# Graph network layers: 128 edges in a tile instead of 126, and row statistics taken two rows at a time

## The chip, the cores and the metric

The kernel runs on one core of one Trainium2 chip. The metric is the device time of one execution in microseconds (us): 1418.37 us before the change, the median of three runs (1418.36 to 1418.48). Engines are written as in the profile: PE is TensorE, PEld its weight load, DVE is VectorE, ACT is ScalarE, POOL is GpSimd, SP is SyncE, which only issues DMAs here.

## The reference

There are 50000 nodes with 128 features (`x`) and 25000 edges, sorted by destination. Two graph layers follow each other, each with a residual and a layer norm over the 128 features:

```
deg       = max(number of edges into a node, 1);  norm = deg ** -0.5
agg       = segment_sum(x[src] * norm[src], dst) * norm
x         = layernorm(x + tanh(agg @ W.T + b))
msg_in    = concat(x[src], x[dst], edge_attr)                  # 128 + 128 + 64
messages  = (silu(msg_in @ w1 + b1) @ w2 + b2) * sigmoid(msg_in @ wg + bg)
agg       = segment_sum(messages, dst) / deg
x         = layernorm(x + silu(concat(x, agg) @ wu + bu))
```

layernorm is `(x - mean) / sqrt(var + 1e-5)`. Most nodes have no edge into them. Their `agg` is zero, so both layers can be worked out for them from their own row alone.

## The kernel before

**Tiles and groups.** The edges lie in tiles of K = 126 edges, in 128 columns: the two spare columns repeat the keys (the destination) of the first and of the last edge of the tile. GT = 4 tiles make a group, and the number of groups is rounded up to an even one, G = 50. Nodes come in pairs of groups of 512 rows: 49 pairs, each with PT = 8 rows of 128 features per partition.

**Three stages.** (1) Preparation: keys, run ends, counts and a table with one entry per node. Meanwhile POOL gathers `x[src]` for all edges, one indirect DMA per tile (L1214, recorded as L1204), and SP writes the rows to memory (`store_h`). (2) Stage B, the first layer for edges and both layers for all nodes as if they had no edge. It is a loop over steps `s`; from `s` = E0 = 9 each step also handles one group of edges. (3) Stage C/D, the second layer for edges, one group per step, software-pipelined over all engines; the rows are scattered into the output by POOL (L1251).

**What orders stage B.** Each engine runs its own instruction list in a fixed order. POOL issues 8 gathers per group: four of the node table (`tabs`) and four of `x[dst]` (`bxd`). It may be at most NTAB = 4 groups ahead of DVE's `edge_weights` (L462 to L467), which signals with L466. DVE's list per step (`step_b`, L543 to L578) is: the small arithmetic that turns statistics into scale and shift for the step's rows (`norm_batch_b`, with `inv_sqrt`), and between its dependent links, one per slot, other work through `beside`: four `carry_b` (L493), which wait for PE's `sums_b` (L908), one `residual_b` (L499), one `first_sum` (L403) on 8 rows and their eight statistics `first_stat` (L409). Then come four `statistic_b` (L504) of the edges, `edge_weights`, `select_b` (L476), and for the pair started two steps earlier `second_sum` (L416) with eight `second_stat` (L421). ACT applies scale and shift row by row (L703, L725, L731) once DVE has signalled `shift_b` (L541).

A pair is started by a schedule (L177 to L186): 64 units per step before E0, 57 of 64 after it, none in the last steps. So 11 pairs are started before the first edge step, and 38 after it.

**Statistics.** `bn_stats` reads a row of numbers and writes six: count, mean and sum of squared deviations of the elements at even places, and the same three of those at odd places. Before the change one instruction reads one row of 128 features; L518 to L524 join the halves of every row into mean and variance. In stage C/D the same is done by `stats` (L588) and `sums` (L593), in batches of two groups.

Of the kernel before, what the change touches and what calls it, by code (L numbers as in the profile page):

```python
# [18 lines left out]
def gnn_kernel(nc, x, src, dst, edge_t, W, b, w1, b1, w2, b2, wg, bg, wu, bu, out):  # L19
# [4 lines left out]
    K = P - 2  # L24
    GT = 4
    T_REAL = -(-E // K)
    T = -(-T_REAL // (2 * GT)) * 2 * GT
# [34 lines left out]
    with ctx:  # L62
# [41 lines left out]
        half_edge = sb("half_edge", [P, 1])  # L104
# [14 lines left out]
        tab_i = sb("tab_i", [P, HI], I32)  # L119
# [52 lines left out]
        st_b = sb("st_b", [P, NC, 6])  # L172
        tmp_b = sb("tmp_b", [P, 4, NC])
# [41 lines left out]
        class Norm:  # L215
            def __init__(self, name, n):
                self.st = sb(name + "_st", [P, n, 6])
                self.tmp = sb(name + "_tmp", [P, 4, n])
                self.mean, self.var, self.mhalf = (sb(name + t, [P, n]) for t in ("_mean", "_var", "_mhalf"))
# [8 lines left out]
        NBATCH = G // 2  # L228
# [12 lines left out]
        block = ctx.enter_context(nc.Block())  # L241

# [23 lines left out]
        def _(v):  # L266
# [24 lines left out]
            nc.vector.tensor_copy(key[:, :, K:K + 1], key[:, :, 0:1])  # L291
            link(nc.vector.tensor_copy(key[:, :, K + 1:P], key[:, :, K - 1:K]))
# [69 lines left out]
            nc.vector.memset(rows[:, QD, :, K:P], 0.5)  # L362
# [12 lines left out]
            nc.vector.tensor_tensor(cols[:, QB, :], cols[:, QB, :], valid[:, :], ALU.mult)  # L375
            link(nc.vector.tensor_scalar(half_edge[:, :], node_i[:, 0:1], float(K), 0.5, ALU.is_lt, ALU.mult))
            link(nc.vector.scalar_tensor_tensor(weight1[:, :], weight1[:, :], half_edge[:, 0:1], valid[:, :], ALU.mult, ALU.mult))
# [40 lines left out]
            def second_stat(k, at, t):  # L418
                if t == 0:
                    v.wait_ge(sN["z2"], k + 1)  # L420
                ins = nc.vector.bn_stats(st_b[:, SECOND + at * PT + t, :], nh[k % NH][:, t, :])  # L421
                if t == PT - 1:
# [3 lines left out]
            def first_two(i):  # L426
                if i in (0, 10):
                    first_sum(i // 10)
                elif i < 20:
                    for t in range(PT):  # L430
                        if t == (i % 10) - 1:
                            first_stat(i // 10, i // 10, t)
# [855 lines left out]
```

## Time and profile before

| | |
|---|---|
| median of three runs | 1418.37 us |
| profiled execution, its own time | 1416.62 us |
| span of its core (first to last instruction) | 1414.9 us |
| DVE busy | 1124.3 us, 79%, 4820 instructions |
| POOL busy | 1035.0 us, 73%, 1011 instructions |
| PE busy | 970.5 us, 69%, 5915 matmuls |
| ACT busy | 715.6 us, 51%, 1633 instructions |
| mean granted TensorE clock | 0.814 of full |

The profile is one execution. Busy is the time in which an engine has at least one instruction under way; issuing a DMA, semaphores and registers do not count. A share over the whole span mixes the stages, which have different limits, so the rows below are taken stage by stage. In a list of instructions in order of time the columns are start, duration, engine, line, operation, output<-input, shape; durations of neighbours can overlap, so what an instruction costs its engine is the distance from its start to the next start.

### The profile page before, as it was taken

How to read it: one execution, taken by the hardware profiler on the slowest of the kernel's cores; microseconds unless marked ns; L12 is line 12 of the kernel's file. 1: busy time of each engine (PE TensorE's matmuls, PEld its weight loads, DVE VectorE, ACT ScalarE, POOL GpSimd, SP SyncE). 2: the span in 40 equal slices, each digit the busy share in tenths (PEclk: the TensorE clock that was granted, in tenths of full speed). 3: DMA queues.
4: the chain of work that ended last, by engine and by line, in shares of the span. 5: the costliest groups of instructions: out<-in, count | busy, mean ns of one | idle time of the engine just before them, and what ended most of it. 6: DMA issues, size and time to landing. Idle time of an engine off the chain costs nothing. (4 is left out here: it accounts for less than half of the span.)

```text
span 1414.9 us, 22141 instructions
## 1 busy us (share of the span) xinstructions
PE 970.5 (69%) x5915; PEld 779.6 (55%) x5915; DVE 1124.3 (79%) x4820; ACT 715.6 (51%) x1633; POOL 1035.0 (73%) x1011
## 2 busy tenths in 40 slices
PE   4474421457655656666656435999999999999991
PEld 1121421456645645655545334787878878787870
DVE  9999723789999999999999662777777787778772
ACT  0000542768978988969969521234343434343341
POOL 6777777777777777777777746367777777777745
PEclk8566665667878777778868656999999999999995
DMA  5533367777778778787887726455554545454520
GB/s 139 147 103 102 100 183 235 216 242 231 235 243 252 229 240 253 235 258 232 248 255 205 198 52 181 129 155 167 155 168 153 174 149 178 149 175 152 166 73 30
DMA packets 224170, 254.34 MB, mean 180 GB/s; under 512 B 33314, under 2 KB 138623, under 8 KB 224046
## 3 DMA queue, kind: packets, MB, share of 16 engines
q1 hardware_dynamic: 192046, 203.24, 46.2%
q0 software_dynamic: 32000, 49.69, 12.8%
q8 instruction: 48, 0.79, 0.2%
q14 instruction: 76, 0.62, 0.1%
HBM read 164.59 MB, written 91.23 MB: 181 GB/s over the span
## 5 line engine op out<-in xcount | busy, mean ns | idle before, releaser
L1204 POOL DMA_INDIRECT room<-in_x_dram,idx_dst x200 | 219.6, 1098 | 61.0 <-issue 60.6
L1204 POOL DMA_INDIRECT room<-x_tab,idx_x x200 | 192.2, 961 | 97.7 <-issue 59.1
L1204 POOL DMA_INDIRECT tabs<-node_tab,idx_src x200 | 218.0, 1090 | 61.0 <-issue 58.8
L1251 POOL DMA_INDIRECT out_dram<-room,idx_out x200 | 198.9, 995 | 86.3 <-issue 60.2
L703 ACT ACTIVATE room<-room,shift_b,rstd_b 128x128 f32<-128x128 f32 x392 | 155.9, 482 | 200.1 <-DVE shift_b L541 200.0
L1204 POOL DMA_INDIRECT room<-in_x_dram,idx_src x200 | 203.7, 1019 | 68.4 <-issue 60.7
L815 PE MATMUL bank<-ident,room 128*128 128x128 f32 x800 | 146.0, 338 | 120.0 <-ACT room L703 91.1
L908 PE MATMUL bank<-room 128*128 128x128 f32 x400 | 85.4, 381 | 180.4 <-issue 174.3
L815 PEld LDWEIGHTS bank<-ident,room 128*128 128x128 f32 x800 | 122.2, 178 | 129.7 <-ACT room L703 92.7
L908 PEld LDWEIGHTS bank<-room 128*128 128x128 f32 x400 | 73.6, 275 | 189.6 <-issue 184.6
L725 ACT ACTIVATE room<-room,shift_b,rstd_b 128x128 f32<-128x128 f32 x392 | 155.6, 485 | 0.0
L633 DVE SCALAR_TENSOR_TENSOR room<-room,bank 128x128 f32<-128x128 f32 x200 | 69.5, 347 | 97.1 <-PE bank L980 87.6
L889 PEld LDWEIGHTS bank<-wux,room 128*128 128x128 f32 x784 | 131.5, 237 | 7.0
L889 PE MATMUL bank<-wux,room 128*128 128x128 f32 x784 | 127.2, 316 | 0.0
L868 PE MATMUL bank<-bias,onesb 128*128 128x512 bf16 x198 | 88.9, 449 | 47.4 <-DVE room L493 29.8
L409 DVE BATCH_NORM_STATS2 st_b<-room 128x6 f32<-128x128 f32 x392 | 109.2, 284 | 0.0
L403 DVE TENSOR_TENSOR room<-room,plain_h 128x1024 f32<-128x1024 f32 x49 | 59.6, 1217 | 51.4 <-DMA room<-in_x_dram 51.4
L773 ACT ACTIVATE room<-bank,b1c 128x512 f32<-128x512 f32 x50 | 34.4, 687 | 109.9 <-PE bank L953 109.9
L820 PE MATMUL bank<-hot_hi,hot_lo 126*128 126x391 f16 x200 | 64.2, 466 | 35.8 <-DVE hot_hi L316 35.7
L493 DVE SCALAR_TENSOR_TENSOR room<-room,bank 128x128 f32<-128x128 f32 x200 | 69.0, 345 | 19.7 <-PE bank L908 19.1
L731 ACT ACTIVATE room<-room,shift_b,rstd_b 128x128 f32<-128x128 f32 x200 | 81.9, 483 | 5.2 <-DVE shift_b L541 5.1
L793 ACT ACTIVATE room<-room,shift_d,rstd_d 128x128 f32<-128x128 f32 x200 | 81.6, 482 | 2.3 <-DVE shift_d L675 2.3
(216 smaller groups left out, 2565.1 us busy)
## 6 DMA issues: line engine op xcount, KB each, us to landing
x_tab<-room SPq DMA_DIRECT2D x147, 256.0 KB, 5.6
room<-key_rows SPq DMA_DIRECT2D x100, 256.0 KB, 5.8
room<-first_rows SPq DMA_DIRECT2D x100, 256.0 KB, 6.0
room<-in_x_dram SPq DMA_DIRECT2D x97, 256.0 KB, 4.4
out_dram<-room SPq DMA_DIRECT2D x97, 256.0 KB, 2.9
src_feat<-room SPq DMA_DIRECT2D x50, 256.0 KB, 2.4
room<-src_feat SPq DMA_DIRECT2D x50, 256.0 KB, 6.4
room<-x_tab SPq DMA_DIRECT2D x50, 256.0 KB, 2.8
```

The source lines that it names most:

```text
L409: ins = nc.vector.bn_stats(st_b[:, FIRST + at * PT + t, :], nx[k % NX][:, t, :])
L633: nc.vector.scalar_tensor_tensor(daT[:, u, t * P:(t + 1) * P], dind[:, g % CKEY, t * P:(t + 1) * P], before_it, bank[6][:, t * P:(t + 1) * ...
L703: ins = nc.scalar.activation(nx[k % NX][:, t, :], nx[k % NX][:, t, :], ACT.Identity, bias=shift_b[q][:, c:c + 1], scale=rstd_b[q][:, c:c + 1])
L725: ins = nc.scalar.activation(nh[k % NH][:, t, :], nh[k % NH][:, t, :], ACT.Identity, bias=shift_b[q][:, c:c + 1], scale=rstd_b[q][:, c:c + 1])
L731: ins = nc.scalar.activation(bxd[:, g % NXD, t, :], bxd[:, g % NXD, t, :], ACT.Identity, bias=shift_b[q][:, t:t + 1], scale=rstd_b[q][:, t ...
L793: ins = nc.scalar.activation(dout[:, g % NOUT, t, :], dz[:, g % NZ, t, :], ACT.Identity, bias=shift_d[b % 2][:, at + t:at + t + 1], scale= ...
L815: return nc.tensor.transpose(dest, src_, ident[0:parts, 0:parts])
L868: return mm(dest, onesb[:, :], bias3[:, n, :].unsqueeze(1).to_broadcast([P, GT, D]), start=True, stop=False)
L889: ins = mm(bank[2 + w][:, tile_at(t)], nx1T[:, h % NT, tile_at(t)], wux[:, :], start=False, stop=t == GT - 1)
L908: ins = mm(bank[4 + 2 * (g % 2)][:, tile_at(t)], bxs[:, g % NXS, t, :], bS[:, g % 2, t, :], start=t == 0, stop=t == GT - 1)
L1204: nc.gpsimd.indirect_dma_start(dest, None, table, bass.IndirectOffsetOnAxis(ap=idx[:, at:at + 1], axis=0)).then_inc(s_done, 16)
L1251: nc.gpsimd.indirect_dma_start(out[:, :], bass.IndirectOffsetOnAxis(ap=idx_out[:, at:at + 1], axis=0), dout[:, g % NOUT, t, :], None, boun ...
```

## The change

It has two parts.

First, K becomes 128. The spare columns and what handled them go away (two copies of keys, a fill, a mask of one half per edge, three instructions in the node table). 25000 edges then need 196 tiles, and the number of groups is no longer rounded up to an even one: G = 49. The last batch of statistics in stage C/D covers one group. The schedule of the node pairs goes from 57 to 58 units.

Second, one `bn_stats` takes two rows. A new helper `row_stats` hands it the two rows interleaved, so that even places hold row `t` and odd places row `t + 1`: the instruction reads 256 elements and alternates between two addresses that lie 128 elements (512 bytes) apart. Its six results are then the finished statistics of two rows, and the instructions that joined halves go away. What is left is one for the variance and one for the negative mean; the rest is `inv_sqrt` as before.

```diff
-    K = P - 2
+    K = P
...
-    T = -(-T_REAL // (2 * GT)) * 2 * GT
+    T = -(-T_REAL // GT) * GT
...
-            rate = 64 if s_ < E0 else 0 if s_ >= G + E0 - 4 else 57
+            rate = 64 if s_ < E0 else 0 if s_ >= G + E0 - 4 else 58
...
+        def row_stats(dest, at, z, t):
+            return nc.vector.bn_stats(dest[:, at + t:at + t + 2, :].rearrange("p t c -> p (t c)"), z[:, t:t + 2, :].rearrange("p t d -> p d t"))
...
-                ins = nc.vector.bn_stats(st_b[:, FIRST + at * PT + t, :], nx[k % NX][:, t, :])
-                if t == PT - 1:
+                ins = row_stats(st_b, FIRST + at * PT, nx[k % NX], t)
+                if t == PT - 2:
...
-                nc.vector.tensor_tensor(tmp[:, 0, lo:hi], st[:, :, 1], st[:, :, 4], ALU.add)
-                nc.vector.tensor_tensor(tmp[:, 1, lo:hi], st[:, :, 1], st[:, :, 4], ALU.subtract)
-                chain.link(nc.vector.tensor_tensor(tmp[:, 2, lo:hi], st[:, :, 2], st[:, :, 5], ALU.add), beside, 0)
-                nc.vector.tensor_scalar(mean_b[:, lo:hi], tmp[:, 0, lo:hi], 0.5, None, ALU.mult)
-                chain.link(nc.vector.scalar_tensor_tensor(tmp[:, 3, lo:hi], tmp[:, 1, lo:hi], D / 4.0, tmp[:, 1, lo:hi], ALU.mult, ALU.mult), beside, 1)
-                chain.link(nc.vector.tensor_tensor(tmp[:, 3, lo:hi], tmp[:, 3, lo:hi], tmp[:, 2, lo:hi], ALU.add), beside, 2)
-                chain.link(nc.vector.tensor_scalar(var_b[:, lo:hi], tmp[:, 3, lo:hi], 1.0 / D, EPS, ALU.mult, ALU.add), beside, 3)
+                chain.link(nc.vector.tensor_scalar(var_b[:, lo:hi], st[:, :, 2], 1.0 / D, EPS, ALU.mult, ALU.add), beside, 0)
+                nc.vector.tensor_scalar(mean_b[:, lo:hi], st[:, :, 1], -1.0, None, ALU.mult)
...
-                    if 7 <= i < 7 + PT:
-                        if now:
-                            first_stat(now[0], 0, i - 7)
-                        elif i < 7 + GT and 0 <= g - 2 < G:
-                            statistic_b(g - 2, i - 7)
+                    if 7 <= i < 7 + PT // 2 and now:
+                        first_stat(now[0], 0, 2 * (i - 7))
+                    if i in ((7, 8) if not now else (11,)) and 0 <= g - 2 < G:
+                        for t in (2 * (i - 7),) if not now else range(0, GT, 2):
+                            statistic_b(g - 2, t)
...
-                    if (i - 4) % 2:
+                    if (i - 4) % 2 or i - 4 == G - 1:
```

On DVE in stage B, at the turn from one step to the next, where `room` is the big working area, `st_b` the statistics and `bank` a PSUM bank. Before:

```order
L416 TENSOR_TENSOR room<-room 128x1024
L421 BN_STATS st_b<-room 128x6 x8
L518 TENSOR_TENSOR tmp_b<-st_b 128x28
L519 TENSOR_TENSOR tmp_b<-st_b 128x28
L520 TENSOR_TENSOR tmp_b<-st_b 128x28
L521 TENSOR_SCALAR mean_b<-tmp_b 128x28
L522 SCALAR_TENSOR_TENSOR tmp_b<-tmp_b 128x28
L493 SCALAR_TENSOR_TENSOR room<-room,bank 128x128
L523 TENSOR_TENSOR tmp_b<-tmp_b 128x28
L493 SCALAR_TENSOR_TENSOR room<-room,bank 128x128
L524 TENSOR_SCALAR var_b<-tmp_b 128x28
```

The same place after the change:

```order
L411 TENSOR_TENSOR room<-room 128x1024
L240 BN_STATS st_b<-room 128x6 x4
L510 TENSOR_SCALAR var_b<-st_b 128x28
L511 TENSOR_SCALAR mean_b<-st_b 128x28
L256 TENSOR_SCALAR mhalf_b<-var_b 128x28
L257 TENSOR_SCALAR rstd_b<-var_b 128x28
L485 SCALAR_TENSOR_TENSOR room<-room,bank 128x128
```

Eight statistics became four, seven small instructions became two, and the first carry (L493, now L485) stands behind the start of the inverse square root instead of among the sums.

On DVE, at the end of the same batch, where the last statistics stand between the links of the inverse square root and L541 releases ACT. Before:

```order
L261 TENSOR_TENSOR tmp_b<-tmp_b,mhalf_b 128x28
L409 BN_STATS st_b<-room 128x6
L262 SCALAR_TENSOR_TENSOR rstd_b<-tmp_b,rstd_b 128x28
L409 BN_STATS st_b<-room 128x6
L537 TENSOR_TENSOR rstd_b<-rstd_b,settled 128x4
L409 BN_STATS st_b<-room 128x6
L541 SCALAR_TENSOR_TENSOR shift_b<-mean_b,rstd_b 128x28
L504 BN_STATS st_b<-room 128x6 x4
L465 CAST idx_x<-tabs 128x4
```

And after:

```order
L260 TENSOR_TENSOR tmp_b<-tmp_b,mhalf_b 128x28
L240 BN_STATS st_b<-room 128x6
L261 SCALAR_TENSOR_TENSOR rstd_b<-tmp_b,rstd_b 128x28
L240 BN_STATS st_b<-room 128x6
L524 TENSOR_TENSOR rstd_b<-rstd_b,settled 128x4
L240 BN_STATS st_b<-room 128x6 x2
L528 TENSOR_TENSOR shift_b<-mean_b,rstd_b 128x28
L457 CAST idx_x<-tabs 128x4
```

Every link still has a statistic behind it. The two statistics of the edges now come ahead of the instruction that releases ACT (L541, now L528), where four came behind it.

## Rows read from the trace of the kernel before

**Rows 1.** Busy time by stage: window, PE, PEld, DVE, ACT, POOL, clock, DMA share, GB/s.

```profile
276.00:762.00 486.00, 294.91 (x1712) 267.08 (x1710) 462.93 (x2186) 402.38 (x968) 381.33 (x344) 0.77 0.78 240
762.00:836.00 74.00, 36.74 (x179) 31.91 (x179) 53.30 (x282) 37.97 (x93) 55.98 (x56) 0.62 0.58 159
...
867.00:1377.00 510.00, 508.93 (x3514) 407.23 (x3515) 379.00 (x1365) 191.21 (x377) 357.35 (x365) 1.00 0.50 153
```

**Rows 2.** POOL's waits over the whole span: total us, times, longest.

```profile
POOL room L1204 <- issue: 180.5, 592, 0.3
...
POOL tabs L1204 <- DVE weight L466: 2.1, 7, 0.3
```

**Rows 3.** DVE's waits from 287 to 762 us (stage B with node pairs).

```profile
DVE room L493 <- PE bank L908: 10.7, 6, 2.0
```

**Rows 4.** DVE's waits from 762 to 836 us (last edge steps, no pair started).

```profile
DVE idx_x L465 <- DMA tabs<-node_tab,idx_src: 9.8, 5, 3.4
DVE room L493 <- PE bank L908: 8.4, 5, 1.7
```

**Rows 5.** DVE in order of time, one full step of stage B.

```profile
549.25 1.22 DVE L416 TENSOR_TENSOR room<-room 128x1024 f32<-128x1024 f32 x1
550.50 1.64 DVE L421 BATCH_NORM_STATS2 st_b<-room 128x6 f32<-128x128 f32 x8
552.18 0.21 DVE L518 TENSOR_TENSOR tmp_b<-st_b 128x28 f32<-128x28 f32 x1
...
555.27 1.21 DVE L403 TENSOR_TENSOR room<-room,plain_h 128x1024 f32<-128x1024 f32 x1
...
566.81 1.22 DVE L403 TENSOR_TENSOR room<-room,plain_h 128x1024 f32<-128x1024 f32 x1
```

**Rows 6.** POOL in order of time, the same step.

```profile
549.69 1.60 POOL L1204 DMA_INDIRECT tabs<-node_tab,idx_src  x1 [0.30 <-issue]
551.59 0.94 POOL L1204 DMA_INDIRECT room<-in_x_dram,idx_dst  x1 [0.30 <-issue]
...
555.33 1.97 POOL L1204 DMA_INDIRECT room<-in_x_dram,idx_dst  x1 [0.30 <-issue]
```

**Rows 7.** POOL's groups, 300 to 780 us: busy us, mean ns, idle before.

```profile
L1204 POOL DMA_INDIRECT room<-in_x_dram,idx_dst x170 | 190.3, 1120 | 51.8 <-issue 51.8
L1204 POOL DMA_INDIRECT tabs<-node_tab,idx_src x171 | 187.4, 1096 | 52.1 <-issue 50.0 <-DVE weight L466 2.1
```

**Rows 8.** DVE in order of time, the sums of a batch with nothing between.

```profile
844.22 0.15 DVE L518 TENSOR_TENSOR tmp_b<-st_b 128x4 f32<-128x4 f32 x1
...
845.23 0.17 DVE L257 TENSOR_SCALAR mhalf_b<-var_b 128x4 f32<-128x4 f32 x1
```

**Rows 9.** Groups by shape, whole span, 28 columns: busy us, mean ns, idle before.

```profile
L519 DVE TENSOR_TENSOR tmp_b<-st_b 128x28 f32<-128x28 f32 x38 | 7.6, 200 | 0.0
L523 DVE TENSOR_TENSOR tmp_b<-tmp_b 128x28 f32<-128x28 f32 x38 | 6.8, 180 | 0.0
```

**Rows 10.** Groups by shape, 833 to 848 us, 4 columns.

```profile
L523 DVE TENSOR_TENSOR tmp_b<-tmp_b 128x4 f32<-128x4 f32 x3 | 0.5, 161 | 0.1
L519 DVE TENSOR_TENSOR tmp_b<-st_b 128x4 f32<-128x4 f32 x3 | 0.5, 155 | 0.0
```

**Rows 11.** Groups by shape, whole span: DVE on 1024 and on 512 columns.

```profile
L416 DVE TENSOR_TENSOR room<-room 128x1024 f32<-128x1024 f32 x49 | 59.6, 1217 | 12.0 <-ACT room L719 12.0
...
L499 DVE TENSOR_TENSOR room<-room 128x512 f32<-128x512 f32 x50 | 34.1, 683 | 0.1
```

**Rows 12.** ACT in order of time, one full step of stage B.

```profile
547.17 3.18 ACT L703 ACTIVATE room<-room,shift_b,rstd_b 128x128 f32<-128x128 f32 x8 [0.35 <-DVE shift_b L541]
...
557.24 0.58 ACT L739 ACTIVATE room<-bank 128x512 f32<-128x512 f32 x1
```

**Rows 13.** The chain that ended last, in stage C/D: start, us, what.

```profile
1000.07 1.05 PE bank L953 x2
...
1010.29 1.05 PE bank L953 x2
```

More of the change, by code:

```diff
@@ L428, in first_two @@
                     first_sum(i // 10)
[L429 to L432, printed above, removed]
+                elif 1 <= i % 10 <= PT // 2:
+                    first_stat(i // 10, i // 10, 2 * (i % 10 - 1))
             v.wait_ge(s_pe0, 5)
@@ L445, in _ @@
             link(nc.vector.scalar_tensor_tensor(tab[:, 3, :], tab[:, 0, :], -1.0, tab[:, 3, :], ALU.add, ALU.add), first_two, 14)
-            link(nc.vector.tensor_scalar(tab_i[:, :], tab[:, 3, :], 0.5 - K / 2, 1.0 / K, ALU.add, ALU.mult), first_two, 15)
-            link(nc.vector.tensor_copy(tab[:, 6, :], tab_i[:, :]), first_two, 16)
-            link(nc.vector.scalar_tensor_tensor(tab[:, 3, :], tab[:, 6, :], float(P - K), tab[:, 3, :], ALU.mult, ALU.add), first_two, 17)
+            for i in range(15, 18):
+                first_two(i)
             link(nc.vector.tensor_tensor(tab[:, 6, :], tab[:, 3, :], tab[:, 7, :], ALU.subtract), first_two, 18)
@@ L533, in norm_batch_b @@
                         v.wait_ge(sN["out"], seconds_[-1] + 1)
[L534 removed]
+                inv_sqrt(chain, rstd, var_b[:, lo:hi], mhalf_b[:, lo:hi], tmp, beside, 1)
                 if edges:
@@ L562, in step_b @@
                 else:
-                    for i in range(15):
+                    for i in range(12):
                         beside(i)
-                if 0 <= g - 2 < G and now:
-                    for t in range(GT):
-                        statistic_b(g - 2, t)
                 for k in now[1:]:
                     first_sum(k)
-                    for t in range(PT):
+                    for t in range(0, PT, 2):
                         first_stat(k, 1, t)
@@ L576, in step_b @@
                     second_sum(k)
-                    for t in range(PT):
+                    for t in range(0, PT, 2):
                         second_stat(k, a, t)
@@ L588, in stats, with sums @@
             def stats(nm, at, z, n):
[L589 to L604 removed]
+                for t in range(0, n, 2):
+                    ins = row_stats(nm.st, at, z, t)
+                return ins
+            def sums(nm, lo, hi):
+                chain.link(nc.vector.tensor_scalar(nm.var[:, lo:hi], nm.st[:, lo:hi, 2], 1.0 / D, EPS, ALU.mult, ALU.add))
+                inv_sqrt(chain, nm.rstd[:, lo:hi], nm.var[:, lo:hi], nm.mhalf[:, lo:hi], nm.tmp[:, lo:hi])
             chain = Chain(v, sem("s_chain_d"))
@@ L669, in norm_batch @@
             def norm_batch(b):
-                chain.link(statistics_d(2 * b + 1))
+                chain.link(statistics_d(min(2 * b + 1, G - 1)))
                 if b >= 2:
@@ L1261, in edge_columns @@
     rows, width = a.shape
-    per = 126
-    tiles = -(-(-(-rows // per)) // 8) * 8
+    per = 128
+    tiles = -(-(-(-rows // per)) // 4) * 4
     laid = np.zeros((tiles * per, width), a.dtype)
```

55 lines of the change are left out of this document (17 added, 38 removed).

## The prediction

> **What bounds the kernel now.** I read three views in this order: busy time by stage, each engine's waits inside a stage, and instructions in order of time through one step.
>
> The stages have different limits. In stage C/D (867 to 1377 us) PE is busy 508.93 of 510 us at a granted clock of 1.00 [rows 1], and the same matmul comes back after 10.22 us [rows 13]: one group costs 10.22 us of PE. In stage B (276 to 836 us) two engines share the limit. POOL issues gathers without a stop: of its idle time ahead of gathers nearly all is the fixed 0.30 us between two of them, and it waited for DVE's release of a table slot 7 times, 2.1 us in all [rows 2]. A gather takes 0.94 + 0.30 us [rows 6]; eight make 10.0 us. But from 300 to 780 us their means are 1.120 and 1.096 us [rows 7], so 341 gathers with gaps took 377.7 + 103.9 = 481.6 us, 11.3 us for eight. The excess comes from DVE. The gather begun at 549.69 ends at 551.29, which is 0.82 us after DVE's 1024-column sum (549.25 to 550.47) has ended; the one begun at 555.33 ends at 557.30, again 0.82 us after L403's end at 556.48 [rows 5, 6]. A long DVE sum with two SBUF inputs holds a gather back until it ends. The Trainium skill (SBUF — State Buffer, Who interferes with whom) infers that a `tensor_tensor` does not hold descriptor generation back, since it takes the read side alone. This trace differs, and the measurement decides; by the page POOL's group would be 10.0 us.
>
> DVE is the other limit. A full step lasts 566.81 - 555.27 = 11.54 us [rows 5]. From 276 to 762 us it is busy 462.93 of 486 us [rows 1], and its main wait there is 10.7 us, for PE ahead of the carries [rows 3]. After 762, when no pair is started, DVE is the one that waits: 9.8 us for table gathers, 8.4 us for PE [rows 4].
>
> **The one less group.** In C/D it removes 10.2 us of PE (and POOL's eight transfers there). In the preparation it removes four gathers of 1.25 us on a POOL that does not pause, 5.0 us; POOL then reaches stage B 5 us sooner, and the node table was ready ahead of it before, so DVE's first edge step moves with it. The fewer histogram and preparation instructions I count as nothing: POOL's gathers cover them, and without that cover they would give under 5 us. The tail after PE's last matmul stays: the last batch has one group instead of two, but POOL still has to scatter what waited behind the last step. 128 rows in place of 126 and the lost key copies cost and give nothing.
>
> **What DVE loses and gains per step.** Three terms.
>
> First, the sums. Without anything between them L518 to L524 take from 844.22 to 845.23, 1.01 us [rows 8]. Two of seven instructions stay, with one link: about 0.20 + 0.09 = 0.29 us, as the distances of such instructions there suggest. Gain 0.72 us in a step where DVE does not wait for the first carry. Where it waits for PE, as in 6 + 5 steps [rows 3, 4], the gain is swallowed: 48 - 11 = 37 steps, 26.6 us.
>
> Second, the lost group's share of DVE. A full step of 11.54 us less what belongs to its pair (two sums of 1024 columns at about 1.2 us, 16 statistics at 0.21) leaves 5.8 us, since the pairs stay 49.
>
> Third, the statistics themselves, on which all depends. Eight now take 552.18 - 550.50 = 1.68 us, 0.21 each [rows 5]. DVE's cost per element in a plain stream is (1217 - 683) / 512 = 1.04 ns [rows 11], so 128 elements are 0.133 us and 0.077 us is fixed. The new instruction has 256 elements. At the plain rate it takes 0.267 + 0.077 = 0.34 us against 0.42 for two: a gain of 0.08. But it reads with a jump at every element, and the trace shows what such reads do. L519 reads single numbers 24 bytes apart out of `st_b`, L523 reads dense ones. From 4 to 28 columns L523 grows from 161 to 180 ns, 0.8 ns per column; L519 grows from 155 to 200, 1.9 ns per column [rows 9, 10]. That is near two cycles of 1.04 ns. At 2.08 ns the new instruction takes 0.533 + 0.077 = 0.61 us: 0.19 us more than the two it replaces. The bounds are 0.34 and, if the price were that of L519's two scattered inputs added up once more (3.1 ns), 0.87 us. I take 0.61, since it is the row nearest to the new read; against it stands that L519 has two such inputs and the new instruction one.
>
> The Trainium skill (Advanced Engine Details and Errata, SBUF Cachelines) says that reads which reach another 16-byte line at every access pay a penalty, since two hits on a line are needed to cover the memory's latency. Rows 9 and 10 agree with it; no row here shows it for one input.
>
> The count: 38 first sums and 40 second sums fall into stage B (11 pairs and 9 pairs are before it), four statistics each, 312; the edges add 49 x 2 = 98. 410 x 0.19 = 77.9 us more. All of it is on DVE's path, since DVE had almost no idle time there. A full step becomes 11.54 - 0.72 + 10 x 0.19 = 12.7 us, above POOL's 11.3, so DVE alone sets the pace and POOL runs ahead until its four table slots are full. With POOL ahead, the 9.8 us of waits for tables at the end of the stage go [rows 4]. In C/D DVE is busy 379 of 510 us [rows 1]; 98 statistics more by 0.19 us hide beside PE, as do the shorter sums. Without that cover they would cost about 19 us.
>
> **Sum.** Stage B: +77.9 - 26.6 - 5.8 - 9.8 = +35.7. Preparation -5.0, C/D -10.2. Together +20.5 us on the profiled execution's own 1416.62 (its span of 1414.9 and 1.7 around it), 1437.1. The median lies 1.75 us above that execution, so 1438.9; I forecast 1438, slower by 1.4%. The sign changes where the 410 statistics cost 20.5 / 410 = 0.05 us less each, at 0.56 us, or 1.9 ns an element. That is close to the value taken, so the forecast's direction is not safe even if its mechanism is right.
>
> **Rivals.**
>
> 1. *The interleaved read runs at the plain rate, and stage B speeds up.* This is the rival on the other side. For it: only one input jumps, and L519's slope may come from two at once. Against it: the slope itself. Place: the 410 statistics in stage B. A full DVE step is then 11.54 - 0.72 - 10 x 0.08 = 10.0 us. Next in line is ACT, whose full step takes from 547.17 to 557.82, 10.65 us [rows 12], and POOL with 10.0 us and whatever holds it meets. If the 41 steps with pairs come down from 11.3 to about 10.9 (between ACT's 10.65 and POOL's pace), 16 us go there, 10.9 with the lost group, 5.0 and 10.2 beside: -42, so 1376. Its spread is 1362 (all at ACT's pace) to 1388.
>
> 2. *Plain rate, but the holds on POOL stay as they are.* The 98 long sums are as many as before, and a hold depends only on where the sum falls between two gathers. POOL's pace stays 11.3 us a group: -11.3 - 5.0 - 10.2 = -26.5, so 1392. Against it: DVE, no longer late, follows the gathers at a fixed distance, and the holds may fall elsewhere.
>
> 3. *The price is between, 1.4 to 1.8 ns an element.* An instruction takes 0.44 to 0.54 us; DVE's full step is 11.0 to 12.1, about as before. 1395 to 1425.
>
> 4. *It is dearer still,* up to the bound of 0.87 us: 410 x 0.26 more, 107 us above the forecast.
>
> That the change does not do what it says I leave out: the lists above show both parts.
>
> **Chances.** Forecast 0.57 (its own range 1424 to 1453: 0.03 us on each of 410 statistics either way), rival 1 0.20, rival 2 0.12, rival 3 0.07, rival 4 0.04. I let the range run from 1375 to 1454: it leaves out rival 4 and the lower half of rival 1. A measurement of this kernel can tell about 0.2% (2.8 us) from no change. Faster: rivals 1 and 2 and half of rival 3, 0.36. Same: 0.04, from the edge of the forecast and of rival 3. Slower: 0.60.
>
> **What would show it.** The mean distance between two neighbouring new statistics (0.61 us; 0.34 in rivals 1 and 2) decides. If I am right, DVE's full step is about 12.7 us and has no wait for tables, POOL waits for L458 (DVE's release of a slot) for some 50 us or more, gathers keep means near 1.1 us, and ACT's waits for DVE grow. If POOL never waits for DVE, the mechanism is wrong. C/D should last 10.2 us less, with the same 10.22 us per group at clock 1.00; were it longer per group, DVE's statistics were not hidden there. The preparation's gathers should end 5 us sooner.

## The result: faster by 2.4%, where slower by 1.4% was forecast

The changed kernel takes 1385.8 us (median of 4 runs, 1379.99 to 1387.15) where the kernel before takes 1418.42 us in the same comparison. The ratio is 0.9761, with a 95% interval of 0.9733 to 0.979. Measured once more later it gave 0.9775 (0.9753 to 0.9797). The forecast was 1438 us; the direction was wrong. The time lies between rival 2 (1392) and rival 1 (1376), and 52 us below the forecast.

The profiled execution took 1379.99 us, the lowest of the four, against 1416.62 us for the one of before: 36.6 us between these two, 32.6 us between the medians. First its span, then its busy time by stage with the columns of [rows 1], the stages starting and ending earlier now.

```profile
span 1377.4 us, 20733 instructions
...
270.00:750.00 480.00, 295.85 (x1770) 262.61 (x1770) 433.93 (x1610) 416.10 (x1009) 375.11 (x344) 0.82 0.82 249
...
842.00:1342.00 500.00, 497.97 (x3431) 397.65 (x3432) 346.91 (x1114) 187.20 (x369) 349.79 (x357) 0.99 0.60 153
```

DVE was busy 95% of stage B before (462.93 of 486 us, [rows 1]) and is busy 90% of it now; ACT rose from 83% to 87%. C/D is still PE's alone.

**Where the time went.** Two places in the trace cut the difference into stages: the node table's gathers on POOL, and the chain that ended last in C/D. In the changed kernel (start, us, ...):

```profile
270.19 1.37 POOL L1179 DMA_INDIRECT tabs<-node_tab,idx_src  x1 [0.32 <-issue]
...
806.08 0.94 POOL L1179 DMA_INDIRECT tabs<-node_tab,idx_src  x1 [0.30 <-issue]
...
848.57 1.05 PE bank L928 x2
...
874.51 1.05 PE bank L928 x2
884.73 1.05 PE bank L928 x2
...
1333.44 1.05 PE bank L928 x2
```

The same places in the kernel before:

```profile
275.70 0.94 POOL L1204 DMA_INDIRECT tabs<-node_tab,idx_src  x1 [0.30 <-issue]
...
828.98 0.94 POOL L1204 DMA_INDIRECT tabs<-node_tab,idx_src  x1 [0.30 <-issue]
...
871.96 1.05 PE bank L953 x2
...
1367.04 1.05 PE bank L953 x2
```

- Preparation: 275.70 to 270.19, 5.5 us sooner. Later traces of kernels with this same preparation have 267.62 (e11) to 272.28 (e9), so a single trace is good to about 2 us here.
- Stage B, from first to last table gather: 553.28 to 535.89 us, 17.4 us less. One group at before's pace is 11.3 of them; the other 6.1 us are a faster pace.
- C/D, from the first to the last recurrence of the matmul that opens a group: 495.08 to 484.87 us, 10.2 us less, one group. A group still takes 10.22 us (874.51 to 884.73), as in [rows 13].
- Behind the last of them: 47.9 us before, 44.0 us now, 3.9 us less.

With 0.5 us less between the last table gather and C's first matmul that makes the 37.5 us by which the span is shorter; the profiled executions' times differ by 0.9 us less.

**The statistics.** The changed kernel's DVE through one full step (start, us, engine, line, operation); L240 is the new statistic, L510 the first of the two sums that stayed, L411 and L398 the long sums, L457 the first reader of a table slot.

```profile
548.46 1.21 DVE L411 TENSOR_TENSOR room<-room 128x1024 f32<-128x1024 f32 x1
549.70 1.42 DVE L240 BATCH_NORM_STATS2 st_b<-room 128x6 f32<-128x256 f32 x4
551.16 0.18 DVE L510 TENSOR_SCALAR var_b<-st_b 128x28 f32<-128x28 f32 x1
...
553.91 1.22 DVE L398 TENSOR_TENSOR room<-room,plain_h 128x1024 f32<-128x1024 f32 x1
...
559.21 0.17 DVE L457 CAST idx_x<-tabs 128x4 int32<-128x4 f32 x1 [1.50 <-DMA tabs<-node_tab,idx_src]
```

Four statistics stand between 549.70 and 551.16, 0.36 us each with the wait behind the last; neighbours elsewhere in the trace start 0.34 to 0.35 us apart. That is the plain rate (0.267 + 0.077 = 0.34), not the 0.61 us of the forecast. And DVE, whose waits in this part of the stage were for PE [rows 3], now waits for a table gather, 1.50 us in this step. Its waits from 285 to 750 us, and POOL's two groups from 275 to 772 us (busy us, mean ns, idle before):

```profile
DVE idx_x L457 <- DMA tabs<-node_tab,idx_src: 13.4, 10, 3.6
...
L1179 POOL DMA_INDIRECT tabs<-node_tab,idx_src x178 | 195.0, 1095 | 54.3 <-issue 54.3
L1179 POOL DMA_INDIRECT room<-in_x_dram,idx_dst x180 | 194.2, 1079 | 54.9 <-issue 54.9
```

All of POOL's idle time is the fixed 0.30 us between gathers. It waits for nobody, and DVE now waits for it: POOL sets stage B's pace. That pace is 4 x (1.095 + 1.079) + 8 x 0.305 = 11.14 us a group, where the same sum over [rows 7] gives 11.3. An undisturbed gather takes 0.943 us, so 1.15 us of each group are time in which gathers are held back by DVE's sums.

### The profile page after: what moved, and what is told of

It reads as the page before. It is cut to its first block and busy times, and to the rows that moved or that the text cites. A ratio compares the mean times of both kernels' runs of the same rounds, so it can differ in the third digit from the quotient of the medians.

```text
span 1377.4 us, 20733 instructions
## 1 busy us (share of the span) xinstructions
PE 940.1 (68%) x5823; PEld 752.3 (55%) x5823; DVE 1028.0 (75%) x3708; ACT 706.5 (51%) x1620; POOL 1007.3 (73%) x991
## 5 line engine op out<-in xcount | busy, mean ns | idle before, releaser
L678 ACT ACTIVATE room<-room,shift_b,rstd_b 128x128 f32<-128x128 f32 x392 | 155.8, 482 | 193.9 <-DVE shift_b L528 193.9
L1179 POOL DMA_INDIRECT room<-in_x_dram,idx_dst x196 | 209.5, 1069 | 59.7 <-issue 59.7
L1179 POOL DMA_INDIRECT room<-in_x_dram,idx_src x196 | 197.8, 1009 | 68.7 <-issue 59.5
L790 PE MATMUL bank<-ident,room 128*128 128x128 f32 x792 | 136.7, 321 | 140.1 <-ACT room L678 112.8
L790 PEld LDWEIGHTS bank<-ident,room 128*128 128x128 f32 x792 | 109.9, 166 | 154.5 <-ACT room L678 119.3
L240 DVE BATCH_NORM_STATS2 st_b<-room 128x6 f32<-128x256 f32 x490 | 190.3, 423 | 1.7
L883 PE MATMUL bank<-room 128*128 128x128 f32 x392 | 74.4, 349 | 135.5 <-issue 129.4
L883 PEld LDWEIGHTS bank<-room 128*128 128x128 f32 x392 | 64.2, 248 | 143.4 <-issue 137.2
L864 PE MATMUL bank<-wux,room 128*128 128x128 f32 x784 | 132.4, 325 | 0.0
L398 DVE TENSOR_TENSOR room<-room,plain_h 128x1024 f32<-128x1024 f32 x49 | 59.7, 1219 | 62.6 <-DMA room<-in_x_dram 62.6
L795 PE MATMUL bank<-hot_hi,hot_lo 128*128 128x391 f16 x196 | 55.1, 419 | 42.0 <-DVE hot_hi L313 42.0
L618 DVE SCALAR_TENSOR_TENSOR room<-room,run_end,bank 128x128 f32<-128x128 f32 x196 | 55.0, 343 | 37.2 <-PE bank L790 30.7
L485 DVE SCALAR_TENSOR_TENSOR room<-room,bank 128x128 f32<-128x128 f32 x196 | 68.0, 347 | 18.4 <-PE bank L883 18.2
```

The source lines that it names most:

```text
L240: return nc.vector.bn_stats(dest[:, at + t:at + t + 2, :].rearrange("p t c -> p (t c)"), z[:, t:t + 2, :].rearrange("p t d -> p d t"))
L485: nc.vector.scalar_tensor_tensor(baT[:, g % NAT, t * P:(t + 1) * P], bfirst[:, g % NKEY, t * P:(t + 1) * P], before_it, bank[4 + 2 * (g % ...
L678: ins = nc.scalar.activation(nx[k % NX][:, t, :], nx[k % NX][:, t, :], ACT.Identity, bias=shift_b[q][:, c:c + 1], scale=rstd_b[q][:, c:c + 1])
L790: return nc.tensor.transpose(dest, src_, ident[0:parts, 0:parts])
L864: ins = mm(bank[2 + w][:, tile_at(t)], nx1T[:, h % NT, tile_at(t)], wux[:, :], start=False, stop=t == GT - 1)
L883: ins = mm(bank[4 + 2 * (g % 2)][:, tile_at(t)], bxs[:, g % NXS, t, :], bS[:, g % 2, t, :], start=t == 0, stop=t == GT - 1)
```

## The experiments

The theory after the result had three parts: (1) the new statistic costs the plain 0.34 us, since a read that alternates between two rows is another case than one with a step of 24 bytes; (2) with DVE faster, stage B is bound by POOL; (3) what stage B still loses there are the holds. Its rivals: the 24-byte slope was a matter of two inputs; or the stage model was wrong and would have failed at 0.61 us too.

### e1: the disputed costs by themselves

```
+for i in range(4): bn_stats(out, ones[:, 0:256])                  # L677
+for i in range(4): bn_stats(out, two rows of 128, alternating)    # L679
+for i in range(4): bn_stats(out, 128 values, dense)               # L681
+for i in range(4): bn_stats(out, 128 values, 24 bytes apart)      # L683
+...  tensor_tensor, 128 values: dense; one input, both inputs 24 bytes apart
```

> The changed kernel with 44 more VectorE instructions behind its last batch of statistics, four of each kind back to back, on constants; their cost is the distance from start to start. Theory A (one jumping input streams at the plain rate, two jumping inputs of one instruction share something and halve it): bn_stats on 256 numbers costs 0.34 us dense and 0.34 us interleaved 512 bytes apart; on 128 numbers 0.21 us dense and 0.21 us with a step of 24 bytes; tensor_tensor on 128 numbers 0.20 us dense, 0.20 us with one jumping input, 0.33 us with two. Theory B (a step of 24 bytes halves the rate, the interleaved read of two rows is a case of its own because it keeps coming back to two places): bn_stats with a step of 24 bytes 0.34 us, tensor_tensor with one jumping input 0.33 us, interleaved bn_stats 0.34 us all the same.

The probes in order of time (start, us for all four); the cost of one is the distance to the next group's start by four.

```profile
1361.54 1.40 DVE L677 BATCH_NORM_STATS2 probe_st<-ones 128x6 f32<-128x256 f32 x4
1362.86 1.41 DVE L679 BATCH_NORM_STATS2 probe_st<-ones 128x6 f32<-128x256 f32 x4
1364.18 0.86 DVE L681 BATCH_NORM_STATS2 probe_st<-probe_src 128x6 f32<-128x128 f32 x4
1364.95 1.21 DVE L683 BATCH_NORM_STATS2 probe_st<-probe_src 128x6 f32<-128x128 f32 x4
1366.08 0.88 DVE L685 TENSOR_TENSOR probe<-probe_src 128x128 f32<-128x128 f32 x4
1366.88 1.23 DVE L687 TENSOR_TENSOR probe<-probe_src 128x128 f32<-128x128 f32 x4
1368.02 1.25 DVE L689 TENSOR_TENSOR probe<-probe_src 128x128 f32<-128x128 f32 x4
```

256 dense: 0.33 us. 256 alternating between two rows: 0.33 us. 128 dense: 0.19 us. 128 at 24 bytes: 0.28 us. A sum of 128: 0.20 us dense, 0.285 with one input at 24 bytes, 0.29 with both. So the step is dear with one input as with two, by 0.09 us over 128 elements, 0.7 ns an element and not 1.04. The forecast's guess that two inputs make it worse falls, and so does its transfer to the new read, which costs nothing extra.

### e8: what in a read is dear

```
+for step in (1, 2, 3, 4, 6, 8, 16): four bn_stats of 128 values, `step` values apart
+for t in (2, 4, 8, 16): four bn_stats of 256 values, alternating between t rows in 1 KB
```

> The changed kernel with statistics of constants appended at the end of VectorE's work, each form four times back to back, to be read from the distances of their starts. 128 elements at a step of 4, 8, 12, 16, 24, 32 and 64 bytes; then 256 elements that alternate between 2, 4, 8 and 16 rows in one kilobyte (512, 256, 128 and 64 bytes apart); then 8 rows 512 bytes apart of 32 elements each, and 2 rows 2048 bytes apart of 128 each. The first probe gave 0.19 us for 128 dense and 0.28 us for 128 at 24 bytes, and 0.33 us for 256 dense or between 2 rows. Theory L (each new stretch of memory costs, one that stays in reach costs nothing): the time of 128 elements rises with the step and stops rising once every element lies in a stretch of its own, at 0.28 us; reads that alternate between few rows cost nothing, and between many rows cost as the 24-byte step does, 0.5 us for 256. Theory S (the step inside the innermost run counts, whatever it comes back to): then two rows should have been dear too, which the first probe speaks against unless only steps below some size cost; it would show as 512 and 256 bytes free, and 64 and 128 bytes dear.

The first of each four, in order of time (L675 steps of 4, 8, 12, 16, 24, 32, 64 bytes; L678 two, four, eight rows):

```profile
1363.71 0.29 DVE L675 BATCH_NORM_STATS2 probe_st<-probe_src 128x6 f32<-128x128 f32 x1
1364.50 0.28 DVE L675 BATCH_NORM_STATS2 probe_st<-probe_src 128x6 f32<-128x128 f32 x1
1365.27 0.31 DVE L675 BATCH_NORM_STATS2 probe_st<-probe_src 128x6 f32<-128x128 f32 x1
1366.18 0.37 DVE L675 BATCH_NORM_STATS2 probe_st<-probe_src 128x6 f32<-128x128 f32 x1
...
1370.68 0.41 DVE L678 BATCH_NORM_STATS2 probe_st<-probe_src 128x6 f32<-128x256 f32 x1
1371.99 0.58 DVE L678 BATCH_NORM_STATS2 probe_st<-probe_src 128x6 f32<-128x256 f32 x1
```

From the distances by four: 4 and 8 bytes 0.20 and 0.19 us, 12 bytes 0.23, 16 bytes 0.28, 24 bytes 0.28, and 32 and 64 bytes no more than that. Two rows 0.33 us, four rows 0.49, eight and sixteen rows 0.49. Two rows 2048 bytes apart cost 0.33 us as well, and eight rows 512 bytes apart 0.49, so it is the number of rows that counts and not their distance. So a read is free while it takes at least two values from each stretch of 16 bytes, or alternates between two such stretches; from four rows on each element costs about 0.6 ns more. Theory L gave these numbers in advance; theory S, by which rows 256 bytes apart are free, falls with the four rows. The Trainium skill (Advanced Engine Details and Errata, SBUF Cachelines) asks for at least two hits on a 16-byte line to cover the memory's latency, and the steps of 8 and 16 bytes agree to the byte. The same section has a penalty for a different line at every access. Two alternating rows do that and are free here, and the measurement decides: the hits on a line need not follow each other directly, as long as two lines are in play. Three rows were not measured.

### e7: is the alternating read free inside stage B too?

```
-bn_stats(..., z[:, t:t + 2, :].rearrange("p t d -> p d t"))
+bn_stats(..., z[:, t:t + 2, :].rearrange("p t d -> p (t d)"))
```

> The changed kernel, with each statistic reading its 256 values one after another and not alternating between two rows 512 bytes apart (so the statistics are of mixed rows and the normalised values are not the reference's; nothing else differs). Theory B (the alternating read of two rows costs nothing beyond its elements, 0.34 us a statistic either way, as the probe at the end of the kernel had it): the time of the changed kernel, 1383 to 1390 us, and the same mean near 0.42 us for the statistic. Theory A (the alternating read is dearer in the crowded stage B, beside gathers and ScalarE, than at the kernel's quiet end): at least 0.05 us less a statistic, some 20 us less VectorE time in stage B, 1365 to 1380 us.

1387.91 us, ratio 0.9792 (0.9771 to 0.9813), against 0.9761 and 0.9775 for the changed kernel: no gain. The alternating read is free there too. (This kernel leaves out the separation of the two rows, so its normalised values are not the reference's.)

### e4: is the stage model right if the price is as forecast?

```
 def row_stats(...):
+    nc.vector.bn_stats(extra[...], ones[:, 0:184])     # 184 x 1.04 + 77 = 0.27 us
```

> The changed kernel with one more bn_stats on 184 constants (0.27 us by 1.04 ns an element and 0.077 us fixed) behind every new statistic, so that a statistic costs 0.61 us, the price that the forecast took. Theory A (only the price of the forecast was wrong, its model of the stages holds): VectorE's full step 12.7 to 13.0 us, GpSimd waits for table slots 50 us and more, 1438 us. Rival (the model itself was off, for instance VectorE's work hides beside the gathers): under 1425 us.

1443.19 us, ratio 1.0187 (1.0166 to 1.0207): 27 us slower than before, where the forecast had +20.5. Two starts of L462 (the step's weights), 13.1 us apart, and POOL's waits from 285 to 750 us:

```profile
555.52 0.15 DVE L462 TENSOR_TENSOR weight<-tabs,rdst 128x4 f32<-128x4 f32 x1
568.65 0.15 DVE L462 TENSOR_TENSOR weight<-tabs,rdst 128x4 f32<-128x4 f32 x1
...
POOL room L1183 <- DMA x_tab<-room: 54.1, 24, 3.7
...
POOL tabs L1183 <- DVE weight L462: 5.7, 5, 1.2
```

With the forecast's price the forecast's picture comes: DVE sets the pace and POOL stops for it. It stops at another place than named, though. The slots of `x[dst]` come free only when their rows have been stored to `x_tab`, and these are missed ten times as long as the table slots (54.1 against 5.7 us). Seen from the changed kernel, 410 x 0.27 = 111 us more work on DVE cost 57 us. The rest was covered by DVE's waits and by the holds: a gather's mean falls there to 1.02 and 1.03 us.

### e2 and e3: each part alone

```
e2: K = P, 49 groups, and statistics as before (one row each, L518 to L524 kept)
e3: K = P - 2, 50 groups, and statistics two rows at a time
```

> The kernel before with 128 edges in a tile and 49 groups, statistics row by row as before. Theory A (each stage loses one group at its own pace, stage B's pace stays at 11.3 us a group): -5 in the preparation, -11 in stage B, -10 in stage C/D, 1392 us; full VectorE step 11.54 us. Rival (stage B is bound by VectorE, which loses only 5.8 us with the group): 1397 us. Rival (the whole gain of the change comes from the group): 1386 us.

> The changed kernel with 126 edges in a tile and 50 groups, statistics two rows at a time. Theory A (a full VectorE step falls to 10.5 us and VectorE no longer limits stage B; then GpSimd's gathers with their holds limit it at 10.9 to 11.1 us a group): 1405 to 1412 us. Rival (GpSimd set the pace before already, so the statistics give nothing): 1418 us, within 0.2%. Rival (ScalarE's 10.65 us step is the new pace throughout): 1395 us.

The tiles alone: 1393.47 us, ratio 0.9835 (0.9813 to 0.9857), 22.3 us less. The statistics alone: 1408.96 us, ratio 0.9956 (0.9938 to 0.9974), 6.9 us less. Together 29.2 of the 32 us: two thirds of the gain is the group that is gone, and the statistics' work, though DVE was 95% busy, gives little. The expectation for the tiles alone (1392) was met by other parts than named: in e2's trace stage B, from first to last table gather, took 547.69 us, 5.6 less than before and not 11 (its gathers were held longer, 64.9 us in all against 60.4), while 3.8 us came from the end of the kernel, which nobody had counted. Where the statistics' saving went stands in DVE's waits of e3, from 285 to 750 us:

```profile
DVE idx_x L464 <- DMA tabs<-node_tab,idx_src: 32.9, 17, 4.3
```

In the kernel before this wait is not among DVE's between 287 and 762 us; they are the 10.7 us for PE [rows 3] and 1.3 us of others. What DVE saves, it spends in waiting for POOL's gathers.

### e5 and e6: the long sums in pieces

```
-tensor_tensor(nx, nx, plain_h, ADD)                  # 128 x 1024
+for c in range(0, PT, PT // n): tensor_tensor(...)   # n pieces; e5: n = 4, e6: n = 2
 (the same in second_sum)
```

> The changed kernel, with each of the two long sums of a node tile (128 x 1024) written as four instructions of 128 x 256. VectorE gives out the same sums; only the pieces are shorter. In the trace of the changed kernel a gather that runs beside such a sum ends 0.82 us after the sum does, and the excess over 0.943 us a gather adds up to 52.5 us in stage B. Theory H (the hold lasts to the end of the instruction that runs): a hold is bounded by a piece of 0.27 to 0.33 us in place of 1.22, so GpSimd sheds most of the 41 us that stand beside the two long sums; VectorE pays three more fixed starts of about 0.05 to 0.08 us a sum, +0.3 to +0.5 us a step, and lies then at 10.55 + 0.4 = 10.95 beside ScalarE's 10.65 and GpSimd's 10.3 to 10.6; so part of the gain is eaten: 1375 to 1386 us, and waits of VectorE for tables between 300 and 750 us shrink from 23 us towards zero. Theory N (the hold is a matter of how much VectorE moves, not of how long one instruction is): the excess stays at 50 us, and VectorE's extra starts make the step longer: 1386 to 1400 us.

> As the kernel with four pieces, with two pieces of 128 x 512 each. Theory H: a hold is at most a piece of 0.6 us, which leaves half of the excess (some 25 to 35 us in stage B), while VectorE pays one more start a sum, +0.1 to +0.2 us a step: 1376 to 1386 us. Theory N: no less excess, 1385 to 1392 us. The 128 x 512 sum of L491 already held gathers 34 times at 0.5 us each in the changed kernel, which speaks for H.

Four pieces: 1386.33 us, ratio 0.9776 (0.9758 to 0.9794), no gain. Two pieces: 1364.73 us, ratio 0.9621 (0.9582 to 0.9661), 21 us better than the changed kernel. POOL's groups from 275 to 772 us, four pieces first, then two:

```profile
L1184 POOL DMA_INDIRECT tabs<-node_tab,idx_src x173 | 199.1, 1151 | 52.7 <-issue 52.4 <-DVE weight L463 0.3
L1184 POOL DMA_INDIRECT room<-in_x_dram,idx_dst x175 | 193.2, 1104 | 53.4 <-issue 53.4
```

```profile
L1184 POOL DMA_INDIRECT tabs<-node_tab,idx_src x182 | 196.8, 1081 | 55.5 <-issue 55.2 <-DVE weight L463 0.3
L1184 POOL DMA_INDIRECT room<-in_x_dram,idx_dst x183 | 190.1, 1039 | 55.8 <-issue 55.8
```

The pace is 11.46 and 10.92 us a group. The time follows the holds, but not for the reason I had given: four pieces did not shorten the holds. In the trace with two pieces, a gather and the sums beside it:

```profile
453.90 0.69 DVE L496 TENSOR_TENSOR room<-room 128x512 f32<-128x512 f32 x1
453.98 1.43 POOL L1184 DMA_INDIRECT tabs<-node_tab,idx_src  x1 [0.31 <-issue]
454.60 1.29 DVE L400 TENSOR_TENSOR room<-room,plain_h 128x512 f32<-128x512 f32 x2
...
459.61 2.24 POOL L1184 DMA_INDIRECT room<-in_x_dram,idx_dst  x1 [0.30 <-issue]
459.74 1.29 DVE L415 TENSOR_TENSOR room<-room 128x512 f32<-128x512 f32 x2
```

The second gather ends at 461.85, 0.82 us after the end of *both* pieces (461.03): the gather does not get in between them. The first one ends at 455.41, 0.82 us after L496's end at 454.59, although another sum starts at 454.60. Between those two, unlike between the pieces, stand a small product of 28 columns (L260) and waits for semaphores. So theory H (a hold is bounded by a piece) falls, and a new one takes its place, G: the hold lasts while such sums follow each other without a break.

Over the whole of e6's trace from 275 to 772 us this holds for the second sum alone. 15 gathers began before its first piece had ended and were held; 14 of them ended 0.82 us after the second piece. The first sum has two pieces just as close together, and there all 10 such gathers ended 0.82 us after the first piece. One of each, both begun 0.44 us into a sum:

```profile
317.38 1.28 DVE L400 TENSOR_TENSOR room<-room,plain_h 128x512 f32<-128x512 f32 x2
317.82 1.05 POOL L1184 DMA_INDIRECT room<-in_x_dram,idx_dst  x1 [0.30 <-issue]
...
322.49 1.29 DVE L415 TENSOR_TENSOR room<-room 128x512 f32<-128x512 f32 x2
322.93 1.67 POOL L1184 DMA_INDIRECT tabs<-node_tab,idx_src  x1 [0.30 <-issue]
```

What sets the two apart is not shown. The first adds one row of 128 numbers, used for all rows of the piece, where the second adds two full blocks; but up to 270 us, before the edge steps, a few gathers got in between the pieces of the second sum too.

### e9 to e12: repeats, and the pieces set apart

> The changed kernel once more, unchanged, beside the next three on one chip. It gave 1380 to 1387 us before, and its profiled execution was the lowest of four. GpSimd's excess over 0.943 us a gather was 52 us in that execution and 58 to 60 us in three others of nearly the same program, while the last gather of a table left at 806.1 us there and at 812.3, 813.3 and 814.6 us in the three. If the excess is what varies, this one lies at 1380 to 1388 us, and its last table gather and its excess lie on the same line: 1 us of excess, 1 us of time.

> Both long sums of a node tile in two pieces of 128 x 512, once more: it gave 1364.7 us with an excess of 43 us, where four pieces gave 1386.3 us with 65 us. In that trace a gather that met a sum ended 0.82 us after the last of the pieces that follow each other without a gap, not after the first one, so the reason first given for it (a hold bounded by a piece) is not it. Theory P (phase: two or four pieces only shift by tenths of a us when each gather meets which sum, and steps fall into lock with that): repeated, it gives the same 1360 to 1370 us, since the pattern comes again with the same program. Theory V (chance of the execution): it comes out at 1380 us or above this time.

```
e11 (from e6): the first piece of second_sum stands between the 2nd and 3rd selection of
               select_b, the second piece behind the 4th
```

> The kernel with two pieces a sum, and the two pieces of the second sum set apart: the first piece now stands between the second and the third of the four selections of the edge step (128 x 128, one instruction a tile), the second piece behind the fourth. Theory G (GpSimd gets in where the row of sums is broken by another instruction, as it did between the residual sum of 128 x 512 and the first sum behind it, which waits for a semaphore): a gather that meets the second sum is held for one piece, 0.6 us or less, in place of up to 1.3 us; the excess falls from 43 us to some 30 us, and the time by as much as ScalarE's 10.65 us a step leaves, about 5 us: 1355 to 1363 us. Theory K (the hold runs on through instructions of any kind that follow without a gap): the excess stays at 43 us or rises with 0.6 us of selections between the pieces, 1365 to 1380 us.

```
e12 (from the changed kernel): second_sum in two pieces, first_sum whole
```

> The changed kernel with the second sum alone in two pieces, the first one whole. Theory P (phase) expects it near the kernel with both in two pieces if the second sum's meeting with the gathers is what was moved (its share of the excess was 26 us in the changed kernel and 17 to 24 us with two pieces, the first sum's 7.5 us and 2 us): 1365 to 1376 us. If the whole gain came with the first sum, it is at 1380 to 1388 us.

The changed kernel again: 1385.91 us, ratio 0.9775 (0.9753 to 0.9797). Two pieces again: 1366.48 us, 0.9644 (0.9628 to 0.966); its gain is real. Set apart: **1357.7 us, ratio 0.9569 (0.9546 to 0.9592)**, the fastest version of this study. The second sum alone in two: 1379.24 us, 0.9729 (0.9709 to 0.9749), a gain of 7 us over the changed kernel, less than the 1365 to 1376 expected. The trace of e11, with L477 the selections, L414 the pieces of the second sum:

```profile
459.47 0.68 DVE L414 TENSOR_TENSOR room<-room 128x512 f32<-128x512 f32 x1
459.74 1.22 POOL L1193 DMA_INDIRECT tabs<-node_tab,idx_src  x1 [0.30 <-issue]
460.07 0.59 DVE L477 TENSOR_SCALAR room<-room,cols,weight 128x128 f32<-128x128 f32 x2
...
L1193 POOL DMA_INDIRECT tabs<-node_tab,idx_src x186 | 192.2, 1034 | 56.7 <-issue 56.1 <-DVE weight L467 0.6
L1193 POOL DMA_INDIRECT room<-in_x_dram,idx_dst x187 | 191.8, 1026 | 57.0 <-issue 57.0
```

The gather of 459.74 ends at 460.96, 0.81 us after the *first* piece (460.15), although DVE went on with a selection at once, without a gap. It is not alone: of the 27 held gathers of this trace that began before the first piece had ended, 26 ended 0.82 us after that piece; it was 1 of 15 in e6 and 2 of 15 in e10. For the second sum that is theory G with its condition made sharper: not a pause is needed, a selection between the pieces is enough. Theory K falls. The pace is 10.68 us a group, close to ACT's 10.65 us a step [rows 12]: there is not much left to win from the holds.

These kernels lie on one line. The excess is the sum of all gathers' time over 0.943 us each from 275 to 772 us (for the changed kernel 195.0 + 194.2 - 358 x 0.943). Beside it stand the start of the last table gather, the time of the profiled execution, to which the first three columns belong, and the median of all executions:

```
                      pace, us a group   excess, us   last table gather   profiled, us   median, us
e5, four pieces             11.46           64.1           816.98           1390.03        1386.3
the changed kernel          11.14           51.6           806.08           1379.99        1385.8
e9, the same again          11.22           54.6           811.19           1384.79        1385.9
e12, second sum in two      11.21           54.2           807.50           1380.11        1379.2
e6, two pieces              10.92           42.7           794.78           1367.67        1364.7
e10, the same again         10.83           39.1           792.13           1365.28        1366.5
e11, set apart              10.68           32.3           784.79           1357.62        1357.7
```

From e11 to e5 31.8 us more excess go with 32.2 us more time to the last table gather and 32.4 us more in all: as long as POOL waits for nobody, a microsecond of holds is a microsecond of the kernel. The medians must be read beside it. The profiled execution of e5 was its slowest and that of the changed kernel its fastest, and their medians are alike; the traces of e1, e7 and e8, whose stage B has the same long sums, have an excess of 57.6 to 59.6 us. And the 7 us by which e12's median beats the changed kernel's do not show in its pace or its excess, so where they come from stays open.

## Why the prediction was wrong

**The step that failed** is the third term of DVE's step, the price of the new statistic. It was put at 0.61 us and is 0.34 (0.33 by itself in e1). The slope of L519 [rows 9, 10] was read as "each jump costs a second cycle" and carried to a read of another shape. Both halves were off: at 24 bytes the cost is 0.7 ns an element more and not 1.04 (e1), and two alternating rows are not such a read at all (e1, e7, e8). The prediction's own bound of 0.34 us was the value; I had taken what it called the nearest row. With the slope alone put right (1.04 + 0.7 ns for 256 elements, and 0.077) the price would have been 0.52 us, below the 0.56 at which the sign turns, and the same sum would have given about 1402 us: the slope cost the direction, the transfer the rest. That 1385.8 us still lies in the stated range of 1375 to 1454 is no merit of the mechanism, since the range had been widened to take in both signs; the forecast's own range was 1424 to 1453. +77.9 us became 410 x (0.34 - 0.42) = -33 us of DVE work, most of which POOL's pace then swallowed. The text said that the sign turns at 0.56 us, and e4 bears this out in kind: with 0.61 us the kernel is slower by 27 us.

**The sums** were a second mis-sized term, hidden by the first. 0.72 us a step was read from a batch with nothing between [rows 8]. In a full step the seven sums stood among the carries. From the first sum to L403 it took 555.27 - 552.18 = 3.09 us in [rows 5] and 2.93 us one step later (563.88 to 566.81); now it takes 553.91 - 551.16 = 2.75 us. So about 0.2 us is gained in an undisturbed step, and 0.3 in the one of [rows 5]. The condition written beside the term (that DVE does not wait for the first carry) was too weak: the carries used the gaps between linked sums.

**DVE's step** with both corrections: 11.54 - 0.2 - 10 x 0.08 = 10.5 us. Where DVE was not waiting for a table, the trace has this (L458, the step's weights): 10.55 us, twice.

```profile
344.53 0.15 DVE L458 TENSOR_TENSOR weight<-tabs,rdst 128x4 f32<-128x4 f32 x1
355.08 0.15 DVE L458 TENSOR_TENSOR weight<-tabs,rdst 128x4 f32<-128x4 f32 x1
365.63 0.15 DVE L458 TENSOR_TENSOR weight<-tabs,rdst 128x4 f32<-128x4 f32 x1
```

**Preparation -5.0, C/D -10.2.** Measured -5.5 (-3.4 in e9, the same kernel) and -10.2, the latter at the same 10.22 us a group. That DVE's first edge step would move with POOL was wrong: L458 starts first at 288.16 us, and at 287.46 before. The whole of stage B's start is therefore not POOL's.

**The waits for tables**, 9.8 us at the end of the stage, were to go. They grew: 16.3 us there (750 to 815 us), and 13.4 us from 285 to 750 us, where before had none.

**The tail** was to stay, with the reason that POOL still has to scatter what waited. It is 3.9 us shorter (47.9 to 44.0 us behind the last matmul that opens a group), and e2 and e3 tell why: with the group gone and the old statistics it is 44.0 us, with the new statistics and 50 groups 46.2. So it goes with the last batch of one group; the term was put at nothing and is nearly 4 us.

**The rivals.** Rival 2 had the mechanism: POOL does not wait, the holds stay, a group is worth 11.3 us. It comes to 1392, 6 us above the median; the pace won some 8 us (11.3 to 11.14 over 49 groups) and the tail 4, which it did not have. Rival 1 named the limits that come next, ACT's 10.65 us and the holds, but took for granted that the faster DVE would shed half of the holds by itself. That had to be done on purpose, in e11. Rival 3's range of 1395 to 1425 does not follow from its prices: at 0.54 us a statistic the forecast's own sum gives 1438 - 410 x 0.07 = 1409 us.

**What stays open** is why two back-to-back pieces help as much as they do. Which of the meetings changed can be read: gathers that began in the last 0.2 us before the second sum and were then held for over 0.8 us. There are 13 of them in the changed kernel, 14 in e9, 18 in e12 and 18 in e5, but 7 in e6, 3 in e10 and none in e11; from e9 to e10 that alone is 13 of the 15.5 us less excess. The repeats show that the pattern is the program's own. But why splitting the first sum too, which was itself in 3 to 6 us of the excess of e9 and e12, shifts the steps so that gathers miss the second sum is not settled. Nor is it shown why pieces of the first sum let a gather in and pieces of the second mostly do not, or what a selection lacks that a sum has; it reads one row where a sum reads two, and its columns are 128 where the pieces have 512.

## What to carry to other kernels

Price an unfamiliar read by its own shape: a slope measured on one pattern (a fixed step of 24 bytes) says nothing about another (two alternating rows), and when the sign of the forecast hangs on that price, the plain rate deserves at least as much weight as the analogy. An engine that is 95% busy need not be the limit: two that are nearly tied hand the limit to each other, so a saving on one is worth only what the other leaves. Read a chain's cost where other work stands between its links, not where it runs alone.

## What the hardware showed

- A read that alternates between two rows costs nothing (256 values: 0.33 us, as dense), and from four rows on as much as a step of 16 bytes or more (0.49 us). A step of 8 bytes is free.
- A gather on POOL that meets one of DVE's long sums of two SBUF inputs ends 0.82 us after the sum does. Two pieces of the second sum, back to back, held as one: 2.24 us for a gather in place of 0.94. A selection between the pieces let it in (26 of 27 held gathers, against 1 of 15 without), and between back-to-back pieces of the first sum it got in as well (10 of 10 in e6). The Trainium skill (SBUF — State Buffer, Who interferes with whom) infers that `tensor_tensor` leaves descriptor generation alone; for these gathers it does not, and setting the pieces apart was worth 7 to 9 us of the time. What the same section says of a GpSimd instruction that reads SBUF, that a DVE instruction with two SBUF inputs contends with it, is nearer to these traces: the gathers take their row numbers from SBUF (`idx_src`, `idx_dst`). No run here tests whether that read is the reason.
- Cutting the sums into four equal pieces without anything between them did not shorten the holds (64.1 us of excess, where five traces with whole sums have 51.6 to 59.6) and left the median as it was (1386.3 against 1385.9 us).
